# Score matmuls of 256 columns instead of 512, and the masked rows' weight tiles 192 bytes further on in SBUF

## The chip, the cores and the metric

The kernel runs on one core of a Trainium2 chip. The metric is the device time of one execution in microseconds (us). One microsecond has 1000 ns, in which gaps between instructions are given.

## What is computed

One layer of attention over a graph of 4096 nodes with 256 features, fp32 throughout, then a residual and a layer norm. `adj` is a dense 4096 x 4096 mask.

```python
x_bar = jnp.mean(x, axis=0, keepdims=True)
lQ = masked_x @ Wlq
lK = x @ Wlk
lV = x @ Wlv + blv
gQ = masked_x @ Wgq
gK = x_bar @ Wgk
gV = x_bar @ Wgv + bgv
es = masked_x @ Wes
eV = masked_x @ Wev + bev
local_scores = jnp.where(adj_matrix, lQ @ lK.T * scale, jnp.float32(-1000000000.0))
global_scores = gQ @ gK.T * scale
max_score = jnp.maximum(jnp.max(local_scores, axis=1, keepdims=True), jnp.maximum(global_scores, es))
le = jnp.exp(local_scores - max_score)
ge = jnp.exp(global_scores - max_score)
ee = jnp.exp(es - max_score)
denom = jnp.sum(le, axis=-1, keepdims=True) + ge + ee
res = le / denom @ lV + ge / denom * gV + ee / denom * eV
x_recon = jnp.maximum(res, masked_x)
...
x = _layernorm(x + x_recon, axis=-1)
```

## The kernel before

**Tiles and blocks.** The 4096 query rows are 32 tiles of 128 rows, taken in 16 pairs (`i`, with `par` 0 or 1). The 4096 keys are 8 blocks of 512 (`j` or `g`, 0 to 7). A first stage of some 65 us makes the keys `kt_hi`, `kt_lo` and the values `val` for all nodes, and they stay in SBUF. Pairs 2 to 14 run in a loop on every engine; the others are written out.

**Three passes.** Every fp32 product is made of three matmuls in the type fp32r, of operands split into a high and a low part: high x high, high x low, low x high. `three_passes` (lines 488 to 490) issues them, so all large matmuls of the profile have these three lines. Each matmul has its own weight load (PEld in the profile).

**A slot** is one block of the steady state on TensorE (PE). First the scores of the tile's block `j` (`scores`, line 582): 128 masked rows (weights `mt_hi`, `mt_lo`) against 512 keys (moving `kt_hi`, `kt_lo`), over two chunks `cc` of 128 features: 6 matmuls of 512 columns into one PSUM bank. Then the values of a block `g` that lies six blocks back (`weigh_values`): the exponentials of 512 keys as weights (`pt_hi`, `pt_lo`, 4 slices of 128), moving `val` of 256 columns: 12 matmuls. At `j` = 6 come six more, of 258 columns (`self_values`: moving `we_hi`, `we_lo`, weights `mt_hi`, `mt_lo`).

**The other engines.** VectorE (DVE) adds the mask to the scores of a block (L887), and after `j` = 7 takes the row maximum (L895). ScalarE (ACT) makes the exponentials in four pieces (L711). DVE turns 32 x 32 squares (L918), and DMAs on SyncE's queue take them to DRAM and back, which completes the transpose. ACT rounds them to `pt_hi` (L722), DVE makes `pt_lo` (L925), and `pt_ready` releases the weight loads of `weigh_values`. GpSimd (POOL) makes the mask's addend. The order on each engine is written out in its `slot` function; nothing reorders it.

**Places in SBUF.** Tensors lie in each partition in the order of the `sb(...)` calls, each at a multiple of 32 bytes. `kt_hi`, `kt_lo`, `val` come first, then small ones and `we_hi`, `we_lo`, then `m_in`, `mt_hi0`, `mt_hi1`, `mt_lo0`, `mt_lo1` (1024 bytes each), then the two `score` buffers of 16384 bytes (the first stage's buffers, `xs_hi`, `xs_lo`, `wv_hi`, `wv_lo` and others, lie in the same space before them), then `tops` (2 x 64 bytes), `parts` (2 x 32), `own`, ..., `pt_hi`, `pt_lo`.

What matters below is how far the weights of a matmul lie from its moving operand, taken modulo 1024 bytes. It follows from the sizes of the tensors between them; a slice of 128 columns of weights is 512 bytes long, so two numbers stand for each kind:

| matmuls | columns | weights, moving | distance mod 1024, before | after |
|---|---|---|---|---|
| values | 256 | `pt_hi` `pt_lo`, `val` | 832 and 320 | 832 and 320 |
| scores | 512, then 2 x 256 | `mt_hi` `mt_lo`, `kt_hi` `kt_lo` | 640 and 128 | 832 and 320 |
| first stage's values | 256 | `xs_hi` `xs_lo`, `wv_hi` `wv_lo` | 0 and 512 | 0 and 512 |

Of the kernel before, what the change touches and what calls it, by code (L numbers as in the profile page):

```python
# [6 lines left out]
F32 = mybir.dt.float32  # L7
# [5 lines left out]
P = 128  # L13
N = 4096
D = 256
C = D // P
TILES = N // P
PAIRS = TILES // 2
KEYS = 512
BLOCKS = N // KEYS  # L20
SUB = KEYS // P
EDGES = (0, 2, 4, 6, 8)
PIECES = len(EDGES) - 1
# [17 lines left out]
S_BANK, T_BANK, O_BANK, M_BANK, E_BANK = 0, 0, 4, 6, 6  # L41
FIRST_T_BANK = 5
S_BANKS = 4
# [12 lines left out]
def at_least(engine, semaphore, value):  # L56

    if not isinstance(value, int) or value > 0:
        engine.wait_ge(semaphore, value)
# [51 lines left out]
def gnn_resnorm(nc, x, adj, masked_x, wlq, wlk, wlv, blv, wgq, wgk, wgv, bgv, wes, wev, bev, out):  # L111
# [15 lines left out]
    with ExitStack() as ctx:  # L127
        def sb(name, shape, dt, where=ctx):
            return where.enter_context(nc.sbuf_tensor(name, shape, dt))
# [5 lines left out]
        kt_hi = sb("kt_hi", [P, C, N], F32R)  # L135
        kt_lo = sb("kt_lo", [P, C, N], F32R)
# [12 lines left out]
        minus_half = small[:, 15:16]  # L149
        adj_in = sb("adj_in", [P, N], U8)  # L150
        m_in = sb("m_in", [P, C, 2, P], F32)
        mt_hi = [sb(f"mt_hi{k}", [P, C, P], F32R) for k in range(2)]
        mt_lo = [sb(f"mt_lo{k}", [P, C, P], F32R) for k in range(2)]

# [20 lines left out]
        xmean = sb("xmean", [P, C, P], F32, prep)  # L175
        prep.close()
        score = [sb(f"score{k}", [P, N], F32) for k in range(2)]
        tops = [sb(f"tops{k}", [P, 2 + BLOCKS], F32) for k in range(2)]
        parts = [sb(f"parts{k}", [P, PIECES + 2], F32) for k in range(2)]
        own = sb("own", [P, D], F32)  # L180
        by_gv = sb("by_gv", [P, D], F32)
        by_bev = sb("by_bev", [P, D], F32)
# [7 lines left out]
        ps = ctx.enter_context(nc.psum_tensor("ps", [P, 8, KEYS], F32))  # L190
# [294 lines left out]
        def _(pe):  # L485
            def three_passes(o, w_hi, w_lo, m_hi, m_lo, start, stop):

                pe.matmul(o, w_hi, m_hi, start=start, stop=False, skip_group_check=True)  # L488
                pe.matmul(o, w_hi, m_lo, start=False, stop=False, skip_group_check=True)  # L489
                return pe.matmul(o, w_lo, m_hi, start=False, stop=stop, skip_group_check=True)  # L490
# [10 lines left out]
            for _ in range(WARM_UP):  # L501
                last = pe.transpose(ps[:, O_BANK, 0:P], ident[:], ident[:])  # L502
# [46 lines left out]
            for r in range(C):  # L549
                for cc in range(C):  # L550
                    last = pe.matmul(ps[:, M_BANK + r, 0:D], wk_t[:, cc, r * P:(r + 1) * P],
                                     wq_t[:, cc, :], start=(cc == 0), stop=(cc == C - 1))
# [29 lines left out]
            def scores(i, par, j):  # L582
                s = 2 * BLOCKS * i + BLOCKS * par + j
                if j == 0:
                    pe.wait_ge(mt_split, 2 * i + par + 1)
                if isinstance(i, int) and i == 0 and par == 0:
                    pe.wait_ge(k_split, j + 1)
                at_least(pe, s_masked, s + 1 - S_BANKS)
                for cc in range(C):
                    block_keys = slice(j * KEYS, (j + 1) * KEYS)  # L590
                    last = three_passes(ps[:, S_BANK + j % S_BANKS, :], mt_hi[par][:, cc, :],
                                        mt_lo[par][:, cc, :], kt_hi[:, cc, block_keys],
                                        kt_lo[:, cc, block_keys], cc == 0, cc == C - 1)
                last.then_inc(s_ready, 1)

            def transpose_weights(i, par, g):
# [37 lines left out]
            def slot(i, par, j):  # L634
                if exists(i):
                    scores(i, par, j)
                ti, tpar, g = behind(i, par, j, SPLIT_LAG)
                by_pe = exists(ti) and by_tensor_engine(ti, tpar, g)
                if by_pe and not (is_first(ti, tpar) and g > 0):
                    transpose_weights(ti, tpar, g)  # L640
                vi, vpar, vg = behind(i, par, j, VALUE_LAG)
                if exists(vi):
                    weigh_values(vi, vpar, vg)
                if by_pe and is_first(ti, tpar) and g > 0:
                    transpose_weights(ti, tpar, g)
                if isinstance(i, int) and i == 0 and par == 0:
                    global_key(j)
                if j == 6 and exists(i):
                    self_values(i, par)
# [463 lines left out]
```

## Time and profile before

| | |
|---|---|
| time, median of 3 runs | 819.66 us (818.82 to 819.75) |
| the profiled execution: its time, its span | 821.08 us, 819.3 us |
| PE, PEld, DVE, ACT, POOL busy in the span | 803.5, 727.1, 658.8, 339.3, 254.5 us |
| DMA engines' share, traffic over the span | 70.9%, 210 GB/s |
| mean granted TensorE clock | 0.994 of full |

The span runs from the first to the last instruction. A matmul's busy time reaches into the next one, since matmuls are pipelined. What a matmul costs in a stream is therefore the gap from its start to the start of the next, which the timeline gives; differences of two rows, divided by the number of matmuls between them, are used throughout. "PEld" is the weight load, which runs beside the matmul before.

### The profile page before, as it was taken

What the parts mean: (1) busy time and instruction counts of PE and PEld (TensorE: products, weight loads), DVE (VectorE), ACT (ScalarE), POOL (GpSimd) and SP (SyncE); (2) the same over time, 40 slices, a digit from 0 to 9 for tenths busy, and PEclk for the clock granted to TensorE, in tenths of its full rate; (3) what the DMA queues carried; (4) which work ended last, traced back from release to release, by engine and by line L of the source; (5) the groups of instructions that cost most, each with busy time, mean ns of one, the idle gap of its engine ahead of it and who ended that gap; (6) DMA issues with size and microseconds to landing.
All of it is one profiled execution on the core that took longest, in us unless ns stands there. A gap on an engine that the chain in (4) does not pass through costs nothing.

```text
span 819.3 us, 16980 instructions
## 1 busy us (share of the span) xinstructions
PE 803.5 (98%) x5206; PEld 727.1 (89%) x5206; DVE 658.8 (80%) x1383; ACT 339.3 (41%) x594; POOL 254.5 (31%) x295
## 2 busy tenths in 40 slices
PE   7999999999999999999999999999999999999995
PEld 7897899999999999999999999998999999999985
DVE  3777878888888888888888888888888888888874
ACT  2441533344444443344444433344444433344451
POOL 0004233333332333333332333333332233333310
PEclk9999999999999999999999999999999999999998
DMA  7212587787878688786868788776877788787843
GB/s 225 77 51 52 180 252 233 224 245 218 228 205 245 198 254 247 225 236 214 230 206 243 200 248 250 224 240 215 228 211 233 212 236 250 231 239 223 253 121 115
DMA packets 154405, 172.42 MB, mean 210 GB/s; under 512 B 46992, under 2 KB 130064, under 8 KB 154384
## 3 DMA queue, kind: packets, MB, share of 16 engines
q1 hardware_dynamic: 154384, 172.15, 70.9%
q8 instruction: 11, 0.18, 0.1%
q14 instruction: 10, 0.08, 0.0%
HBM read 101.84 MB, written 70.25 MB: 210 GB/s over the span
## 4 chain that ended last, share of the span: by engine, by line
PE 93%; DVE 3%; DMA 2%; issue 1%; ACT 1%; SPq 1%; POOL 0%; POOLq 0%; DVEq 0%; ACTq 0%
PE ps L488 31%; PE ps L490 30%; PE ps L489 30%; DMA spare<-turned 1%; PE ps L510 1%; SPq L345 1%; DVE turned L918 0%; DVE v_sum L804 0%; PE ps L502 0%; DMA score<-spare 0%; DVE score L887 0%; ACT val L676 0%; ACT score L711 0%; PE ps L577 0%; ACT xs_hi L671 0%
## 5 line engine op out<-in xcount | busy, mean ns | idle before, releaser
L722 ACT ACTIVATE pt_hi<-score 128x512 fp32r<-128x512 f32 x252 | 158.7, 631 | 332.6 <-PE ps L490 290.3
L428 POOL TENSOR_SCALAR score<-adj_in 128x1024 f32<-128x1024 uint8 x128 | 135.8, 1061 | 513.3 <-DVE pt_lo L925 409.0
L488 PE MATMUL ps<-val,pt_hi 128*128 128x256 f32 x1024 | 287.2, 280 | 4.9 <-DVE pt_lo L925 4.7
L490 PE MATMUL ps<-val,pt_lo 128*128 128x256 f32 x1024 | 285.8, 279 | 0.0
L489 PE MATMUL ps<-val,pt_hi 128*128 128x256 f32 x1024 | 285.2, 278 | 0.0
L887 DVE CUSTOM_DVE_ANT_0 score<-ps,score 128x512 f32<-128x512 f32 x256 | 173.8, 680 | 89.7 <-PE ps L490 88.0
L488 PEld LDWEIGHTS ps<-val,pt_hi 128*128 128x128 f32 x1024 | 193.0, 188 | 18.0 <-DVE pt_lo L925 7.0
L489 PEld LDWEIGHTS ps<-val,pt_hi 128*128 128x128 f32 x1024 | 194.2, 190 | 10.3
L488 PE MATMUL ps<-kt_hi,mt_hi 128*128 128x512 f32 x512 | 202.9, 396 | 0.2 <-DVE mt_lo L768 0.2
L490 PE MATMUL ps<-kt_hi,mt_lo 128*128 128x512 f32 x512 | 202.3, 395 | 0.0
L489 PE MATMUL ps<-kt_lo,mt_hi 128*128 128x512 f32 x512 | 201.5, 394 | 0.0
L490 PEld LDWEIGHTS ps<-val,pt_lo 128*128 128x128 f32 x1024 | 193.0, 188 | 0.0
L925 DVE TENSOR_TENSOR pt_lo<-score,pt_hi 128x512 fp32r<-128x512 f32 x252 | 185.6, 737 | 8.1 <-ACT pt_hi L722 7.9
L918 DVE STREAM_TRANSPOSE turned<-score 128x1024 f32<-128x1024 f32 x126 | 156.2, 1239 | 21.1 <-ACT score L711 21.1
L711 ACT ACTIVATE score<-score,small 128x1024 f32<-128x1024 f32 x128 | 145.6, 1138 | 0.0
L490 PEld LDWEIGHTS ps<-kt_hi,mt_lo 128*128 128x128 f32 x512 | 96.2, 188 | 22.8
L488 PEld LDWEIGHTS ps<-kt_hi,mt_hi 128*128 128x128 f32 x512 | 96.2, 188 | 12.5 <-DVE mt_lo L768 0.7
L489 PEld LDWEIGHTS ps<-kt_lo,mt_hi 128*128 128x128 f32 x512 | 96.8, 189 | 11.7
L708 ACT ACTIVATE parts<-tops,small 128x2 f32<-128x2 f32 x32 | 9.4, 295 | 90.5 <-DVE small L895 90.5
L439 POOL TENSOR_SCALAR by_bev<-bev_all,parts 128x256 f32<-128x256 f32 x32 | 40.4, 1264 | 0.0
L437 POOL TENSOR_SCALAR by_gv<-gv,parts 128x256 f32<-128x256 f32 x32 | 30.0, 938 | 13.8 <-ACT parts L708 11.0
L444 POOL TENSOR_TENSOR by_gv<-by_gv,by_bev 128x256 f32<-128x256 f32 x32 | 23.6, 737 | 4.4
(98 smaller groups left out, 576.5 us busy)
## 6 DMA issues: line engine op xcount, KB each, us to landing
spare<-turned SPq DMA_DIRECT2D x126, 512.0 KB, 4.2
score<-spare SPq DMA_DIRECT2D x504, 128.0 KB, 3.6
adj_in<-in_adj_dram SPq DMA_DIRECT2D x64, 256.0 KB, 3.4
x_in<-in_x_dram SPq DMA_DIRECT2D x8, 512.0 KB, 3.5
m_in<-in_L_gnn_masked_x_dram SPq DMA_DIRECT2D x64, 64.0 KB, 2.8
fin_in<-in_L_gnn_masked_x_dram SPq DMA_DIRECT2D x32, 128.0 KB, 2.2
fin_in<-in_x_dram SPq DMA_DIRECT2D x32, 128.0 KB, 4.2
out_dram<-y SPq DMA_DIRECT2D x32, 128.0 KB, 2.9
```

The costliest lines, as they stand in the source:

```text
L428: gp.tensor_scalar(score[par][:, cols], adj_in[:, cols], -1.0, MASKED, ALU.add, ALU.mult).then_inc(bias_ready, 1)
L437: gp.tensor_scalar(by_gv[:], gv[:], parts[par][:, PIECES:PIECES + 1], None, ALU.mult).then_inc(gv_scaled, 1)
L439: gp.tensor_scalar(by_bev[:], bev_all[:], parts[par][:, PIECES + 1:PIECES + 2], None, ALU.mult).then_inc(bev_scaled, 1)
L444: gp.tensor_tensor(by_gv[:], by_gv[:], by_bev[:], ALU.add).then_inc(shared_ready, 1)
L488: pe.matmul(o, w_hi, m_hi, start=start, stop=False, skip_group_check=True)
L489: pe.matmul(o, w_hi, m_lo, start=False, stop=False, skip_group_check=True)
L490: return pe.matmul(o, w_lo, m_hi, start=False, stop=stop, skip_group_check=True)
L711: act.activation(score[par][:, cols], score[par][:, cols], ACT.Exp, bias=neg_max[par][:], accum_out=parts[par][:, piece:piece + 1]).then_i ...
L722: act.activation(by_squares(pt_hi[g % 2][:]), transposed(i, par, g, by_tensor_engine(i, par, g)), ACT.Copy).then_inc(pt_hi_ready, 1)
L887: dve.tensor_tensor_reduce(mine, ps[:, S_BANK + j % S_BANKS, :], mine, 1.0, LOWEST, ALU.add, ALU.max, tops[par][:, 2 + j:3 + j]).then_inc( ...
L918: dve.transpose(turned[:, piece].rearrange("p b (k q) -> p k b q", q=B), score[par][:, piece_keys(piece)].rearrange("p (k b q) -> p k b q" ...
L925: dve.tensor_tensor(by_squares(pt_lo[g % 2][:]), transposed(i, par, g, by_tensor_engine(i, par, g)), by_squares(pt_hi[g % 2][:].bitcast(F32)),
```

## The change

`scores` issues the block's scores as two halves of 256 columns, each with its six matmuls, one after the other, into the two halves of the same bank; the semaphore `s_ready` is still raised once, behind the last. Of 6 matmuls and 6 weight loads there are then 12 and 12. `tops` and `parts` are allocated ahead of `mt_hi` instead of behind `score`, so that `mt_hi`, `mt_lo`, the first stage's buffers and `score` lie 192 bytes further on; `own` and all behind it, `pt_hi` and `pt_lo` among them, stay where they were.

```diff
         m_in = sb("m_in", [P, C, 2, P], F32)
+        tops = [sb(f"tops{k}", [P, 2 + BLOCKS], F32) for k in range(2)]
+        parts = [sb(f"parts{k}", [P, PIECES + 2], F32) for k in range(2)]
         mt_hi = [sb(f"mt_hi{k}", [P, C, P], F32R) for k in range(2)]
...
         score = [sb(f"score{k}", [P, N], F32) for k in range(2)]
-        tops = [sb(f"tops{k}", [P, 2 + BLOCKS], F32) for k in range(2)]
-        parts = [sb(f"parts{k}", [P, PIECES + 2], F32) for k in range(2)]
...
-                for cc in range(C):
-                    block_keys = slice(j * KEYS, (j + 1) * KEYS)
-                    last = three_passes(ps[:, S_BANK + j % S_BANKS, :], mt_hi[par][:, cc, :],
-                                        mt_lo[par][:, cc, :], kt_hi[:, cc, block_keys],
-                                        kt_lo[:, cc, block_keys], cc == 0, cc == C - 1)
+                for h in range(KEYS // D):
+                    some_keys = slice(j * KEYS + h * D, j * KEYS + (h + 1) * D)
+                    for cc in range(C):
+                        last = three_passes(ps[:, S_BANK + j % S_BANKS, h * D:(h + 1) * D],
+                                            mt_hi[par][:, cc, :], mt_lo[par][:, cc, :],
+                                            kt_hi[:, cc, some_keys], kt_lo[:, cc, some_keys], cc == 0,
+                                            cc == C - 1)
```

The order of PE around one block's scores in the loop, before (a tile with `par` 0; the last matmul of one block's values, the scores, the first of the next block's values):

```order
L490 MATMUL ps<-val,pt_lo0 128x256
L59 REGISTER_ALU
L488 MATMUL ps<-kt_hi,mt_hi0 128x512
L489 MATMUL ps<-kt_lo,mt_hi0 128x512
L490 MATMUL ps<-kt_hi,mt_lo0 128x512
L488 MATMUL ps<-kt_hi,mt_hi0 128x512
L489 MATMUL ps<-kt_lo,mt_hi0 128x512
L490 MATMUL ps<-kt_hi,mt_lo0 128x512
L609 REGISTER_ALU
L488 MATMUL ps<-val,pt_hi1 128x256
```

The scores of the same place on PE now, from the first to the last:

```order
L488 MATMUL ps<-kt_hi,mt_hi0 128x256
L489 MATMUL ps<-kt_lo,mt_hi0 128x256
L490 MATMUL ps<-kt_hi,mt_lo0 128x256
L488 MATMUL ps<-kt_hi,mt_hi0 128x256
L489 MATMUL ps<-kt_lo,mt_hi0 128x256
L490 MATMUL ps<-kt_hi,mt_lo0 128x256
L488 MATMUL ps<-kt_hi,mt_hi0 128x256
L489 MATMUL ps<-kt_lo,mt_hi0 128x256
L490 MATMUL ps<-kt_hi,mt_lo0 128x256
L488 MATMUL ps<-kt_hi,mt_hi0 128x256
L489 MATMUL ps<-kt_lo,mt_hi0 128x256
L490 MATMUL ps<-kt_hi,mt_lo0 128x256
```

Twelve matmuls of 256 columns stand where six of 512 stood, so that a whole block is 24 matmuls of 256 columns. Nothing else moves on PE; on DVE, ACT, POOL and SyncE the order is unchanged (only line numbers behind the edit grow by two).

## Rows read from the trace of the kernel before

**Rows 1.** The page: busy us of each engine, share of the span, instructions.
```profile
PE 803.5 (98%) x5206; PEld 727.1 (89%) x5206; DVE 658.8 (80%) x1383; ACT 339.3 (41%) x594; POOL 254.5 (31%) x295
```
**Rows 2.** The page: the chain that ended last, by engine.
```profile
PE 93%; DVE 3%; DMA 2%; issue 1%; ACT 1%; SPq 1%; POOL 0%; POOLq 0%; DVEq 0%; ACTq 0%
```
**Rows 3.** Windows: busy us of PE, PEld, DVE, ACT, POOL; clock; DMA share.
```profile
92.00:782.00 690.00, 690.00 (x4509) 626.24 (x4507) 574.11 (x1238) 293.32 (x512) 237.00 (x268) 1.00 0.77 228
```
**Rows 4.** Timeline of PE, one block: start us, duration, line, operation.
```profile
402.76 0.40 PE L488 MATMUL ps<-kt_hi,mt_hi 128*128 128x512 f32 x1
...
404.15 0.28 PE L488 MATMUL ps<-val,pt_hi 128*128 128x256 f32 x1
...
405.56 0.40 PE L488 MATMUL ps<-kt_hi,mt_hi 128*128 128x512 f32 x1
```
**Rows 5.** Timeline of PE, another block, 15 us later.
```profile
417.48 0.39 PE L488 MATMUL ps<-kt_hi,mt_hi 128*128 128x512 f32 x1
...
418.88 0.28 PE L488 MATMUL ps<-val,pt_hi 128*128 128x256 f32 x1
419.00 0.28 PE L489 MATMUL ps<-val,pt_hi 128*128 128x256 f32 x1
...
420.13 0.28 PE L490 MATMUL ps<-val,pt_lo 128*128 128x256 f32 x1
420.25 0.39 PE L488 MATMUL ps<-kt_hi,mt_hi 128*128 128x512 f32 x1
```
**Rows 6.** Timeline of the weight loads (PEld) at block 1 of a tile.
```profile
444.04 0.19 PEld L490 LDWEIGHTS ps<-kt_hi,mt_lo 128*128 128x128 f32 x1
444.33 0.19 PEld L488 LDWEIGHTS ps<-val,pt_hi 128*128 128x128 f32 x1
```
**Rows 7.** Timeline of PE from that place on, to a pair behind the first of rows 4.
```profile
444.62 0.28 PE L489 MATMUL ps<-val,pt_hi 128*128 128x256 f32 x1
...
445.80 0.28 PE L490 MATMUL ps<-val,pt_lo 128*128 128x256 f32 x1
...
448.72 0.40 PE L488 MATMUL ps<-kt_hi,mt_hi 128*128 128x512 f32 x1
```
**Rows 8.** Timeline of PE, the six matmuls of 258 columns and what follows.
```profile
413.98 0.28 PE L488 MATMUL ps<-we_hi,mt_hi 128*128 128x258 f32 x1
...
414.71 0.41 PE L488 MATMUL ps<-kt_hi,mt_hi 128*128 128x512 f32 x1
```
**Rows 9.** Timeline of PE in the first stage, its values of 256 columns.
```profile
28.59 0.28 PE L490 MATMUL ps<-wv_hi,xs_lo 128*128 128x256 f32 x1
...
30.39 0.28 PE L490 MATMUL ps<-wv_hi,xs_lo 128*128 128x256 f32 x1
```
**Rows 10.** Timeline of PE at the end, where values alone run between waits.
```profile
786.57 0.39 PE L488 MATMUL ps<-val,pt_hi 128*128 128x256 f32 x1
...
788.86 0.28 PE L488 MATMUL ps<-val,pt_hi 128*128 128x256 f32 x1
...
789.80 0.28 PE L490 MATMUL ps<-val,pt_lo 128*128 128x256 f32 x1
...
805.30 0.39 PE L488 MATMUL ps<-val,pt_hi 128*128 128x256 f32 x1
```
**Rows 11.** Timeline of PE: the first matmul of the values at block 7.
```profile
438.96 0.28 PE L488 MATMUL ps<-val,pt_hi 128*128 128x256 f32 x1
```
**Rows 12.** Timeline of DVE: the low parts that block 1's values wait for.
```profile
443.59 0.69 DVE L925 TENSOR_TENSOR pt_lo<-score,pt_hi 128x512 fp32r<-128x512 f32 x1
```
**Rows 13.** Timeline of PE, scores alone: 42 of them from the first row on.
```profile
77.75 0.39 PE L488 MATMUL ps<-kt_hi,mt_hi 128*128 128x512 f32 x1
...
87.52 0.60 PE L602 MATMUL ps<-ident,score 128*128 128x128 f32 x4
```
**Rows 14.** Timeline of PE: the same place of a tile, 15 pairs apart.
```profile
92.89 0.39 PE L488 MATMUL ps<-kt_hi,mt_hi 128*128 128x512 f32 x1
...
782.19 0.39 PE L488 MATMUL ps<-kt_hi,mt_hi 128*128 128x512 f32 x1
```

## The prediction, made before the changed kernel ran

> **What bounds the kernel.** I read the page first. PE is busy 803.5 of 819.3 us [rows 1], and the chain that ended last runs over PE for 93% of the span [rows 2]. The windows say where: from 92 to 782 us PE is busy every microsecond at the full granted clock, while DVE has 574 of 690 us and the DMA engines 77% [rows 3]. So in 690 us of the 819 nothing counts but how closely PE's matmuls follow one another, and a wait of another engine counts only where PE has none today. The next view is therefore PE's timeline, and in it the gaps between starts, not the durations.
>
> The reader is to see that equal matmuls do not cost the same. In one block six score matmuls take 404.15 − 402.76 = 1.39 us (232 ns each) and twelve value matmuls 405.56 − 404.15 = 1.41 us (118 ns each): 2.80 us [rows 4]. In a block 15 us later the scores take 1.40 us (233 ns) and the values 1.37, with ten gaps in 1.13 us between the second and the last: 113 ns each; the block takes 2.77 us [rows 5]. Same operands, same clock, two levels. I call them the 113 and the 118 level.
>
> What switches them shows in the trace too. At block 1 of a tile with `par` 0 the weight load of the first value matmul starts 0.29 us behind the load before it [rows 6]; loads start one matmul apart, which is 0.23 us between matmuls of 512 columns [rows 4], so it waited some 0.06 us, for `pt_lo`. PE loses nothing, since the matmul of 512 columns still runs, but the values behind it come at 118 ns (10 gaps from 444.62 to 445.80) [rows 7], and stay so until the matmuls of 258 columns five blocks on; 413.98 is that place one pair earlier, and behind it the values run at 113 [rows 8, 5]. A pair repeats after 448.72 − 402.76 = 45.96 us [rows 4, 7]; the 118 level lasts from about 444.6 − 46.0 = 398.6 to 414.0, a third of it. Fifteen such pairs make the 689.3 us between the same place of tile 1 and of tile 31 [rows 14].
>
> A third level stands in the first stage: value matmuls of the same 256 columns at 120 ns (15 gaps in 1.80 us) [rows 9]. Their weights lie a distance of 0 or 512 from the moving operand; those of the values 832 or 320. That the distance is what separates 120 from 113 and 118 is an inference from these two kinds.
>
> **What the change does, and what it costs.** It removes 6 x 256 = 1536 matmuls of 512 columns and adds 3072 of 256, with as many weight loads; no wait, semaphore or DMA is added, and `s_ready` still comes at the end of the block's last score matmul. So the price is twice the gap of a 256-column score matmul less the gap of a 512-column one. The latter is 232 to 233 ns [rows 4, 5], and 9.77 us / 42 = 233 where scores run alone [rows 13]. The former is not in the trace. Bounds: 113 below (the shortest gap of any 256-column matmul of this type) [rows 5], 120 above [rows 9]. That is 226.6 to 240 for the pair, from 6 ns less to 7 ns more, so a gain or a loss of some 10 us over 1536.
>
> Between the bounds I go by the row that it is nearest to. With the move of 192 bytes the scores' weights lie 832 and 320 from the keys, the very two distances of the values, with the same columns, the same order of passes and the same type. I take the value matmuls: 113.3 ns (1.13 us over ten gaps is 113, and the 24 gaps must end up on either level). The move without the halves, or the halves without the move, would have no such neighbour.
>
> A rule of the Trainium skill speaks against the halves: "TensorE: Matmul & The Clock Gate", section "Back-to-back issue gap", gives a warm gap of N/2.4 + 2.5 ns, a fixed cost per matmul; by it, as an estimate from that page, two halves cost 2.5 ns more than one whole, 3.8 us in all, and the time would be near 823.5. The rows do not show its gaps: it would have 109 and 216 ns where they have 113 to 120 and 232.
>
> Which of the two levels? Once a block is 24 like matmuls, what can move PE off a level is a late weight load or the 258-column matmuls. At the end of the kernel values run alone, with these distances, and restart after waits ten times from 786.57 to 805.30. Eight of them settle at 113 ns after four or five matmuls; the ones of 788.40 and 805.30 stay at 118 (8 gaps in 0.94 us from 788.86) [rows 10]. The 258-column matmuls lead back to 113 today [rows 8, 5]. So I take the 113 level throughout as the likeliest, at about even chance, since a pair has three or four such entries (0.8 x 0.8 x 0.8 = 0.5).
>
> **The sum.** A pair has 16 blocks of 24 gaps of 113.3 ns, 43.51 us, and twice the 258-column matmuls, 0.73 us each [rows 8], unchanged: 44.97 us. What hides PE's waits today grows thinner. From the first value matmul of block 7 at 438.96 to the weight load of block 1 at 444.33 the chain mask, row maximum, exponential, turn, mask, `pt_lo` (ended 443.59 + 0.69 = 444.28) takes 5.37 us [rows 6, 11, 12]. PE will reach that weight load after 47 gaps, 5.33 us, and a 256-column matmul no longer covers a late load: a stall of 0.04 us in each tile with `par` 0, next to nothing in the other. So 45.01 us, 0.95 less than 45.96; 15 pairs give −14.25 us. Scores alone, 84 of 233 ns before 92 us, give 84 x 6 ns = −0.5. The waits at the end belong to other chains and stay. Of DVE's, ACT's and POOL's work nothing is added, and DVE's 574 us fit into 676 (85%). The moved `score`, `tops` and `parts` change no size or count of a transfer; I cost that at nothing, and cover is PE's stream itself.
>
> Sum: −14.7 us against the profiled execution's 821.08, that is 806.4. It lies 1.4 above the median, so I predict 805.0, and 802 to 809 for this case by itself.
>
> **Rivals.**
> - *Scores and values share both levels.* One kind of tile stays at 118, or a part of both, as today. Speaks for it: the wait at block 1 that switches the level today stays, and becomes a stall. Each block at 118 costs 24 x 4.5 = 0.11 us. With today's third, 5.5 blocks of a pair, 0.59 us x 15 = 8.9: 813.9. With one tile of two, 8 blocks, 818. Range 809 to 818.
> - *The 118 level throughout: slower.* Place: the entry behind the 258-column matmuls, whose weights move with `mt_hi`, so that today's way back to 113 need not hold. If both tiles enter at 118 nothing in the stream leads back, and as PE then comes later to block 1 than `pt_lo`, no wait stirs it. 16 x 24 x 117.8 ns = 45.24, with 1.46 46.70 us: +0.74 a pair, +11 in all, 831. It decides from 9.5 blocks of 16 at 118 on: there the gain of 0.95 is used up. Against it: eight restarts of ten.
> - *120 ns for the score halves.* If not the distance but the weight tiles matter: the 258-column matmuls have the same weights and 0.73 / 6 = 122 ns [rows 8]. 1536 x 7.5 = +11.5: 831; with the values drawn along, 24 x 120 a block, 843.
> - *A fixed cost per matmul: slower.* At the 118 level a value matmul takes 117.5 ns (1.41 us / 12) and half a score matmul 116 [rows 4]: 1.5 ns for each of 3072, with the values' levels as now, is 4.6 us, 824.3. Against it: at 113 the 256-column matmul is cheaper than the half [rows 5]. This is the kind of cost of which the Trainium skill's page above, "TensorE: Matmul & The Clock Gate", speaks; its figure gave 823.5.
> - *Nothing*: the halves at half the price of the wholes, levels as now: 819.7.
>
> **Chances and range.** 113 throughout 0.48; both levels 0.24; 118 throughout 0.11; 120 for scores 0.06; a fixed cost 0.05; nothing 0.06. A measurement of this kernel tells about 0.2% (1.6 us) from no change. Faster 0.72, within it 0.06, slower 0.22. The first two cases and the two around the old time lie in 802 to 825 and hold 0.83; the rest at 831 and above is left out.
>
> **What would show it.** The timeline of PE: 113 or 114 ns between all starts of a block, scores and values alike, a block in 2.72 us, a pair in 45.0. PE's instructions 6742 instead of 5206, weight loads alike. The list of waits: new ones of PE's weight load for `pt_lo` at block 1, some 15 of 40 ns; long ones would mean that DVE's chain has become the bound. I am wrong if the score halves show 118 to 120, if values leave 113 where they have it today, or if PE waits at block 1 for more than 0.2 us a tile.

## The result: 1.5% slower

The changed kernel takes 831.12 us (median of 4 runs, 830.42 to 832.01) against 819.7 us (818.82 to 820.71) on the same chip: ratio 1.0151, 95% interval 1.0138 to 1.0164. 805.0 was forecast, with faster at 0.72. The time is that of the rival "the 118 level throughout", to which 0.11 was given.

**The profile after.** The page's engine row, and then the windows of the steady stretch (columns: length, busy us and instructions of PE, PEld, DVE, ACT, POOL, then granted clock, DMA share, GB/s), answer to [rows 1, 3].

```profile
PE 812.6 (98%) x6742; PEld 804.4 (97%) x6742; DVE 661.0 (80%) x1383; ACT 339.8 (41%) x594; POOL 255.3 (31%) x295
```

```profile
92.00:792.00 700.00, 700.00 (x5952) 700.00 (x5951) 575.41 (x1238) 293.57 (x511) 237.97 (x268) 1.00 0.81 225
```

The list of PE's waits has as its largest entry (total us, times, longest)

```profile
PE ps L488 <- DVE pt_lo L927: 5.4, 5, 2.7
```

and none at block 1 of a tile (in the kernel before, the same entry has 4.7 us in 5 waits, the longest 2.4). PE is still busy in every microsecond of the stretch at the full clock, and DVE, ACT and POOL do what they did. New is that the weight loads, PEld, are busy throughout too (626 of 690 us before). That is not the loss: in the version with 64 bytes below, whose matmuls keep to 113.3 ns, they are busy in 500.00 of the 500 us from 200 to 700. So the loss lies in the gaps between matmuls. The timeline of PE shows an ordinary block (start us, duration, line, operation): the first score matmul, the first value matmul, the next block's first score matmul.

```profile
404.48 0.28 PE L488 MATMUL ps<-kt_hi,mt_hi 128*128 128x256 f32 x1
...
405.89 0.28 PE L488 MATMUL ps<-val,pt_hi 128*128 128x256 f32 x1
...
407.31 0.28 PE L488 MATMUL ps<-kt_hi,mt_hi 128*128 128x256 f32 x1
```

Twelve score matmuls take 405.89 − 404.48 = 1.41 us, twelve value matmuls 1.42: 117.8 ns each, 2.83 us a block. Before, a block took 2.80 at its worst and 2.77 at its best [rows 4, 5]. This holds for all blocks of 29 of the 30 tiles that run values and scores in turn behind the first. The other tile shows the forecast block. It enters behind the 258-column matmuls at 116.22 and leaves at 138.70:

```profile
116.22 0.28 PE L488 MATMUL ps<-we_hi,mt_hi 128*128 128x258 f32 x1
...
116.94 0.28 PE L488 MATMUL ps<-kt_hi,mt_hi 128*128 128x256 f32 x1
...
118.30 0.28 PE L488 MATMUL ps<-val,pt_hi 128*128 128x256 f32 x1
...
119.66 0.28 PE L488 MATMUL ps<-kt_hi,mt_hi 128*128 128x256 f32 x1
...
138.70 0.28 PE L488 MATMUL ps<-we_hi,mt_hi 128*128 128x258 f32 x1
...
139.41 0.28 PE L488 MATMUL ps<-kt_hi,mt_hi 128*128 128x256 f32 x1
...
140.82 0.28 PE L488 MATMUL ps<-val,pt_hi 128*128 128x256 f32 x1
```

Scores and values of that tile take 1.36 us each, 113.3 ns a matmul, a block 2.72. Behind the next 258-column matmuls scores take 140.82 − 139.41 = 1.41 us again. So one program, with the same operands and the same clock, can keep either level for a whole tile: 22.48 us at the one, 23.33 at the other (from one group of 258-column matmuls to the next). Two tiles at 117.8 make 46.65 us against 45.96 before. The thirty tiles between the same places as in [rows 14], the first scores behind the 258-column matmuls, are the sum:

```profile
93.61 0.28 PE L488 MATMUL ps<-kt_hi,mt_hi 128*128 128x256 f32 x1
...
792.55 0.28 PE L488 MATMUL ps<-kt_hi,mt_hi 128*128 128x256 f32 x1
```

They take 792.55 − 93.61 = 698.94 us against 689.30, 9.64 more. What lies ahead of them is 0.72 us longer, what follows 0.67 shorter. That is the profiled executions' 830.77 − 821.08 = +9.7 us.

What had to be explained is therefore not the two prices but the choice between them.

### The profile page after: what moved, and what is told of

Same layout as the page of the kernel before. It is cut to its first block, busy times and chain, and to the rows that moved or that the text cites. A ratio compares the mean times of both kernels' runs of the same rounds, so it can differ in the third digit from the quotient of the medians.

```text
span 829.0 us, 20052 instructions
## 1 busy us (share of the span) xinstructions
PE 812.6 (98%) x6742; PEld 804.4 (97%) x6742; DVE 661.0 (80%) x1383; ACT 339.8 (41%) x594; POOL 255.3 (31%) x295
## 4 chain that ended last, share of the span: by engine, by line
PE 93%; DVE 3%; DMA 2%; ACT 1%; issue 1%; SPq 1%; POOL 0%; POOLq 0%; DVEq 0%; ACTq 0%
PE ps L488 31%; PE ps L490 30%; PE ps L489 30%; DMA spare<-turned 1%; PE ps L510 1%; SPq L345 1%; DVE turned L920 0%; DVE v_sum L806 0%; PE ps L502 0%; DMA score<-spare 0%; DVE score L889 0%; ACT val L678 0%; ACT score L713 0%; PE ps L577 0%; ACT xs_hi L673 0%
## 5 line engine op out<-in xcount | busy, mean ns | idle before, releaser
L488 PE MATMUL ps<-kt_hi,mt_hi 128*128 128x256 f32 x1024 | 287.9, 281 | 0.2 <-DVE mt_lo L770 0.2
L489 PE MATMUL ps<-kt_lo,mt_hi 128*128 128x256 f32 x1024 | 287.4, 281 | 0.0
L490 PE MATMUL ps<-kt_hi,mt_lo 128*128 128x256 f32 x1024 | 287.4, 281 | 0.0
L490 PEld LDWEIGHTS ps<-kt_hi,mt_lo 128*128 128x128 f32 x1024 | 196.2, 192 | 0.0
L490 PEld LDWEIGHTS ps<-val,pt_lo 128*128 128x128 f32 x1024 | 196.2, 192 | 0.0
L488 PEld LDWEIGHTS ps<-kt_hi,mt_hi 128*128 128x128 f32 x1024 | 192.2, 188 | 0.7 <-DVE mt_lo L770 0.7
L489 PEld LDWEIGHTS ps<-kt_lo,mt_hi 128*128 128x128 f32 x1024 | 192.4, 188 | 0.0
L437 POOL TENSOR_SCALAR by_gv<-gv,parts 128x256 f32<-128x256 f32 x32 | 30.0, 938 | 14.3 <-ACT parts L710 11.4
```

Source lines behind the costliest of these rows:

```text
L437: gp.tensor_scalar(by_gv[:], gv[:], parts[par][:, PIECES:PIECES + 1], None, ALU.mult).then_inc(gv_scaled, 1)
```

## The experiments

The distances below are those of the weights from the moving operand, mod 1024 bytes, as in the table of "Places in SBUF". "Wide" is a score matmul of 512 columns, "narrow" one of 256.

**One part of the change alone.** First the halves without the move:

```diff
         m_in = sb("m_in", [P, C, 2, P], F32)
-        tops = [sb(f"tops{k}", [P, 2 + BLOCKS], F32) for k in range(2)]
-        parts = [sb(f"parts{k}", [P, PIECES + 2], F32) for k in range(2)]
...
         score = [sb(f"score{k}", [P, N], F32) for k in range(2)]
+        tops = [sb(f"tops{k}", [P, 2 + BLOCKS], F32) for k in range(2)]
+        parts = [sb(f"parts{k}", [P, PIECES + 2], F32) for k in range(2)]
```

> The halves without the move: the scores' weights lie 640 and 128 from the keys, as before. If the distance is what sets the price (distance theory), the score halves leave the 113 and 118 ns of the changed kernel; by the 258-column matmuls with the same weights they would come at about 120 ns, and the time is 831 to 843 us. If the distance plays no part and only the way in which a tile is entered does (entry theory), gaps are 113 or 118 ns and the time 805 to 831 us. If a 256-column score matmul simply costs 118 ns beside its weight load (price theory), it is the changed kernel again, 831 us.

821.73 us (820.46 to 822.95, 10 runs) against 817.9 on that chip, ratio 1.0038 [1.0026, 1.0051]. The timeline of one block, scores, values, next scores:

```profile
418.59 0.28 PE L488 MATMUL ps<-kt_hi,mt_hi 128*128 128x256 f32 x1
...
420.00 0.28 PE L488 MATMUL ps<-val,pt_hi 128*128 128x256 f32 x1
...
421.37 0.28 PE L488 MATMUL ps<-kt_hi,mt_hi 128*128 128x256 f32 x1
```

Scores take 1.41 us (the twelve gaps lie between 112 and 124 ns, mean 117.9), values 1.37 (113.8), in every tile; only the block behind the 258-column matmuls is some 0.02 us longer. The halves by themselves cost little, because the values gain what the scores lose. Then the move without the halves (the loop of the change put back to 512 columns):

```diff
-                for h in range(KEYS // D):
-                    some_keys = slice(j * KEYS + h * D, j * KEYS + (h + 1) * D)
...
+                for cc in range(C):
+                    block_keys = slice(j * KEYS, (j + 1) * KEYS)
...
```

> The move of 192 bytes without the halves, scores of 512 columns. Price theory and entry theory: the gap of a 512-column score matmul stays at 232 to 233 ns and the values run at 113 and 118 as before in some other shares, 810 to 825 us. Distance theory: the gap of the 512-column matmuls changes too, by several ns, which is 1536 x 5 ns = 8 us or more.

817.83 us (815.6 to 818.11, 10 runs), ratio 0.9993 [0.9981, 1.0005]. In the profiled execution wide scores take 1.395 us, and the third of each pair that ran its values at 118 before is gone: values take 1.365 us in all tiles but the first, which stays at 118. Its thirty tiles are 4.9 us shorter than those of the kernel before. The medians show no such gain: the profiled execution took 815.6 us here, 2.2 below the median, and 821.08 before, 1.4 above it. How often the 118 level comes in other executions of either kernel is not shown. By the medians each part alone is nearly free; only together do they cost 1.5%.

**Where the level comes from.** The 258-column matmuls were moved between scores and values of block 6, so that the next scores follow values.

```diff
+                if j == 6 and exists(i):
+                    self_values(i, par)
                 if exists(vi):
                     weigh_values(vi, vpar, vg)
-                if j == 6 and exists(i):
-                    self_values(i, par)
```

> The changed kernel with the six 258-column matmuls between the scores and the values of block 6 instead of behind both. Nothing else differs. Entry theory: the tiles are entered otherwise, and at least some of them run at another level than in the changed kernel, where 1 tile of 30 runs at 113 ns; each tile that goes over to 113 takes off 0.86 us (8 blocks of 24 gaps of 4.5 ns), all of them 25 us. Price theory: 831 us, no tile at 113.

832.63 us (one run), all blocks of 29 tiles at 117.8, and those of the first tile behind its waits. Their place is not it. Next, PE was made to wait in each tile ahead of the values of block 7, so that it restarts, as it does at the end of the kernel, from where the 0.8 was taken [rows 10].

```diff
+                if j == 7 and exists(i) and exists(vi):
+                    pe.wait_ge(s_masked, 2 * BLOCKS * i + BLOCKS * par + BLOCKS)
                 if exists(vi):
                     weigh_values(vi, vpar, vg)
```

> The changed kernel with one more wait: TensorE waits at block 7 of each tile until VectorE has masked that block's scores, about 1 us, and then goes on with the same operands. Entry theory: by the ten restarts at the end of the kernel before, eight tiles of ten go on at 113 ns until their 258-column matmuls, block time 2.72 us; 30 waits of 1 us less 24 x 0.86 us make about 840 us. Price theory: every block stays at 2.83 us and the time is 831 + 30 = 861 us.

867.98 us (one run). The list of PE's waits shows the added one (total us, times, longest):

```profile
PE ps L488 <- DVE tops L891: 29.0, 31, 1.0
```

After it, one tile of 30 settled at 113.3 ns and 29 at 117.8. The values directly behind the wait are at 117.8 already, before any score follows: 10 gaps in 145.16 − 143.98 = 1.18 us.

```profile
143.76 0.38 PE L488 MATMUL ps<-val,pt_hi 128*128 128x256 f32 x1 [0.90 <-DVE tops L891]
143.98 0.28 PE L489 MATMUL ps<-val,pt_hi 128*128 128x256 f32 x1
...
145.16 0.28 PE L490 MATMUL ps<-val,pt_lo 128*128 128x256 f32 x1
```

The odds of eight in ten did not carry over to this place in the program, and this is the assumption on which the forecast stood. They held at their own place: at the end of the changed kernel, where values run alone, eight restarts of eleven settle at 113 again. The waits in the loop are all 0.90 or 0.98 us long, so its thirty tiles repeat one course of events and are hardly thirty independent draws. A tile takes 24.50 or 24.57 us, 1.2 more than without the wait; hence a time 7 us above the price theory's 861.

**Leading the stream back.** Since wide scores at the moved place were followed by values at 113 in all tiles but the first, one block of each tile, the first behind the 258-column matmuls, was made wide again.

```diff
+                if j == 7:
+                    for cc in range(C):
+                        block_keys = slice(j * KEYS, (j + 1) * KEYS)
...
+                else:
                     for h in range(KEYS // D):
```

> The changed kernel, but the scores of block 7, the first block behind the 258-column matmuls of each tile, are computed in 512 columns as before; the other seven blocks stay in halves. Theory 1 (a stretch of like 256-column matmuls keeps the level that it enters, 113.3 or 117.8 ns, and the 258-column matmuls throw it to 117.8; scores of 512 columns throw it back to 113): values of block 7 at 113 to 114 ns, and the seven blocks behind them at 113.3 in both halves and values, 2.720 us a block. A tile then takes 23.327 - 7 x 0.107 - 0.057 = 22.52 us, and 29 tiles give back 29 x 0.806 = 23.4 us: 807 to 808 us. Theory 2 (117.8 ns is simply the price of narrow scores with the weights at this distance): only block 7 gains, its values 12 x 4.5 ns = 0.054 us, 30 times: 829 to 830 us, and the other blocks stay at 2.827 us. Theory 3 (any wide block gives one block of 113 and the level is lost again within the next narrow block): about 826 to 828 us.

810.89 us (810.11 to 811.73, 6 runs) against 820.0: ratio 0.9892 [0.9871, 0.9913], **faster than both kernels**. The timeline from the wide block on:

```profile
409.11 0.40 PE L488 MATMUL ps<-kt_hi,mt_hi 128*128 128x512 f32 x1
...
410.51 0.28 PE L488 MATMUL ps<-val,pt_hi 128*128 128x256 f32 x1
...
411.88 0.28 PE L488 MATMUL ps<-kt_hi,mt_hi 128*128 128x256 f32 x1
...
413.24 0.28 PE L488 MATMUL ps<-val,pt_hi 128*128 128x256 f32 x1
...
414.60 0.28 PE L488 MATMUL ps<-kt_hi,mt_hi 128*128 128x256 f32 x1
```

Wide scores 1.40, their values 1.37, and from then on 1.36 and 1.36 to the tile's end. Nothing differs in the narrow blocks from the changed kernel but what ran before them. To see that it is the wide block and not its place, block 3 was taken instead (`if j == 3`).

> The changed kernel with the scores of block 3 of each tile, not of block 7, in 512 columns. Theory 1 (a level is kept until something throws it; the wide block throws it to 113): blocks 7, 0, 1 and 2 at 117.8 ns (2.827 us), values of block 3 and all of blocks 4, 5 and 6 at 113.3 (2.720 us). A tile takes 23.327 - 0.057 - 3 x 0.107 = 22.95 us; 29 tiles give back 29 x 0.378 = 11 us: 819 to 821 us. Theory 2 (117.8 is the price): as for the wide block 7, 829 to 830 us, blocks 4 to 6 at 2.827 us.

822.98 us (one run), 2 us above the expected time, with the expected 22.95 us a tile. The timeline of one tile: a narrow block ahead of the wide one, the wide one, a narrow one behind it.

```profile
423.38 0.28 PE L488 MATMUL ps<-kt_hi,mt_hi 128*128 128x256 f32 x1
...
424.80 0.28 PE L488 MATMUL ps<-val,pt_hi 128*128 128x256 f32 x1
...
426.21 0.39 PE L488 MATMUL ps<-kt_hi,mt_hi 128*128 128x512 f32 x1
...
427.61 0.28 PE L488 MATMUL ps<-val,pt_hi 128*128 128x256 f32 x1
428.98 0.28 PE L488 MATMUL ps<-kt_hi,mt_hi 128*128 128x256 f32 x1
...
430.34 0.28 PE L488 MATMUL ps<-val,pt_hi 128*128 128x256 f32 x1
```

The block ahead takes 426.21 − 423.38 = 2.83 us, the scores behind 430.34 − 428.98 = 1.36. Blocks 7, 0, 1, 2 of every tile are at 117.8, blocks 4, 5, 6 at 113.3. Last, one wide block in one tile alone (`if j == 7 and isinstance(i, int) and i == 1 and par == 1`).

> The changed kernel with the scores of block 7 in 512 columns in one tile alone, the fourth (pair 1, second tile). Theory 1 with the fall put on the 258-column matmuls: from that block to the next 258-column matmuls 113.3 ns, then 117.8 again in all later tiles: one tile gains 0.8 us, about 830 us. Theory 1 without it (only the start of the stage decides the level, and what is once at 113 stays there over the 258-column matmuls): 27 later tiles gain 0.806 us each, 21.8 us: about 809 us. Theory 2 (117.8 is the price): 831 us with one block of values at 113.

833.47 us (one run): the values behind that block and the seven blocks after it run at 113.3, and from the next 258-column matmuls on all later tiles are at 117.8. The time lies 3 us above the expected 830, but not in the thirty tiles, which take what they take in the changed kernel. So the level is kept within a tile, the wide block led to 113.3 wherever it stood in these three runs, and the 258-column matmuls, where narrow scores follow them, led to 117.8 in all tiles but one. That one, the changed kernel's tile at 116.22, shows that more than the program decides: in this run the instructions up to there are the same, and the tile was entered at 117.8. The theory that 117.8 is simply the price of narrow scores falls with these three.

**The distance.** Fewer of the small tensors were put ahead, or more bytes, with all scores narrow. It is the weights of the scores that this moves; their moving operand stays. First only the maxima, 128 bytes:

```diff
-        parts = [sb(f"parts{k}", [P, PIECES + 2], F32) for k in range(2)]
...
         score = [sb(f"score{k}", [P, N], F32) for k in range(2)]
+        parts = [sb(f"parts{k}", [P, PIECES + 2], F32) for k in range(2)]
```

> The changed kernel with only the maxima (128 bytes) ahead of the masked rows' buffers, and the sums behind the scores' buffers as before: the moving operand of the scores lies 128 bytes further on than before, not 192, so that scores and values stand at different distances (768 or 256 for scores, 832 or 320 for values). Theory 1 (a level is kept only where scores and values stand at one distance; at another distance the narrow scores are uneven and throw the values back to 113, as they did without the move): values at 113.3 to 114, scores at 117 to 118, about 2.78 us a block: 820 to 823 us. Rival (narrow scores fall to 117.8 whatever the distance, once the buffers have been moved at all): 831 us, blocks at 2.827. Rival (at 256 bytes the scores are at 120 ns like the first stage's values): scores 1.44 us, block 2.80: 824 to 827 us.

838.81 us (838.68 to 839.4, 4 runs), ratio 1.0234 [1.0206, 1.0262]: outside all three expected times. One block:

```profile
417.15 0.28 PE L488 MATMUL ps<-kt_hi,mt_hi 128*128 128x256 f32 x1
...
418.59 0.28 PE L488 MATMUL ps<-val,pt_hi 128*128 128x256 f32 x1
...
420.00 0.28 PE L488 MATMUL ps<-kt_hi,mt_hi 128*128 128x256 f32 x1
```

Scores 1.44 us (119.8 ns), as the last rival had it, but the values stay at 1.41. Then one tensor alone ahead, 64 bytes, and, in the second diff, 32 bytes more than the change, 224:

```diff
-        tops = [sb(f"tops{k}", [P, 2 + BLOCKS], F32) for k in range(2)]
-        parts = [sb(f"parts{k}", [P, PIECES + 2], F32) for k in range(2)]
+        tops = [sb("tops0", [P, 2 + BLOCKS], F32)]
...
         score = [sb(f"score{k}", [P, N], F32) for k in range(2)]
+        tops.append(sb("tops1", [P, 2 + BLOCKS], F32))
+        parts = [sb(f"parts{k}", [P, PIECES + 2], F32) for k in range(2)]
```

```diff
         parts = [sb(f"parts{k}", [P, PIECES + 2], F32) for k in range(2)]
+        spare_room = sb("spare_room", [P, 8], F32)
```

> The changed kernel with one of the four small tensors ahead of the masked rows' buffers: they lie 64 bytes further on than before, and scores stand at 704 and 192, values at 832 and 320. Theory 1 (levels are kept only where scores and values stand at one distance): no tile in which scores and values both run at 113.3 or both at 117.8; scores between 117 and 120, values 113.8 to 118, blocks of 2.78 to 2.86 us: 820 to 840 us. Rival (every halved version of a moved layout falls to 117.8): blocks of 2.827, 831 us.

> The changed kernel with 32 bytes more ahead of the masked rows' buffers: scores stand at 864 and 352, values at 832 and 320, 32 apart. Theory 1 in its narrow form (only an equal distance keeps a level): scores and values have unlike prices, and the values leave 117.8 as they do at 640 and 128: 818 to 826 us. Theory 1 in a wide form (a range of distances shares both levels): 117.8 in 29 of 30 tiles, 831 us.

64 bytes: 810.02 us (one run), against everything expected of it, with no wide block at all. 224 bytes: 837.7 us (one run), scores and values both at 118 to 119 and uneven, outside both expected times. The expectation has its distances wrong: the 32 bytes push `own` and all behind it on as well, `pt_hi` and `pt_lo` among them, so the values stand at 864 and 352 too, and it is a second pair of equal distances. My theory that a level is kept only at equal distances falls with the first run, where scores at 704 and 192 keep 113.3 beside values at 832 and 320; and the second shows that equal distances need not give 113.3 or 117.8. Three more runs asked whether it is the distance at all, or the place. First the 64-byte version with 32 bytes more ahead of every buffer:

```diff
+        first_room = sb("first_room", [P, 8], F32)
         kt_hi = sb("kt_hi", [P, C, N], F32R)
```

> The version moved by 64 bytes instead of 192 (all blocks in halves), with 32 bytes more at the very front, so that every buffer lies 32 bytes further on and every distance is as it was: scores 704 and 192, values 832 and 320. Theory (the distance of the weights from the moving operand decides the gaps): the same pattern as with 64 alone, first block behind the 258-column matmuls 1.411 + 1.378 us, then 1.360 and 1.360, tiles of 22.55 and 22.59 us: 809 to 811 us. Rival (the place of the buffers itself decides, so that 32 bytes change it as they did from 192 to 224): another pattern, and 815 to 840 us.

809.06 us (808.41 to 811.36, 5 runs) against 819.1: ratio 0.9888 [0.9873, 0.9904]. The timeline from the 258-column matmuls on:

```profile
409.12 0.28 PE L490 MATMUL ps<-kt_hi,mt_hi 128*128 128x256 f32 x1
...
410.53 0.28 PE L490 MATMUL ps<-val,pt_hi 128*128 128x256 f32 x1
...
411.91 0.28 PE L490 MATMUL ps<-kt_hi,mt_hi 128*128 128x256 f32 x1
...
413.27 0.28 PE L490 MATMUL ps<-val,pt_hi 128*128 128x256 f32 x1
```

The first scores still take 1.41 us; then the stream finds 113.3 by itself (1.38, 1.36), in every tile but the first, where it takes a block more. All places differ by 32 bytes, and the pattern is that of the 64-byte version, tile for tile within 0.1 us. Then the small tensors at the very front, and between keys and values (the diffs show where they went; they are gone from ahead of `mt_hi`):

```diff
+        tops = [sb(f"tops{k}", [P, 2 + BLOCKS], F32) for k in range(2)]
+        parts = [sb(f"parts{k}", [P, PIECES + 2], F32) for k in range(2)]
         kt_hi = sb("kt_hi", [P, C, N], F32R)
```

```diff
+        tops = [sb(f"tops{k}", [P, 2 + BLOCKS], F32) for k in range(2)]
+        parts = [sb(f"parts{k}", [P, PIECES + 2], F32) for k in range(2)]
         val = sb("val", [P, N // P, 2 * D], F32R)
```

> The changed kernel with the four small tensors at the very front: keys, values and masked rows all lie 192 bytes further on, the weights of the values not. Scores stand at 640 and 128 as before the change, values now at 640 and 128 too. Theory (the pair of distances decides, and equal distances keep either level): each tile is at 113.3 or at 117.8 ns throughout, as in the changed kernel, so tiles of 22.48 or 23.33 us and 807 to 831 us, with no uneven scores. Rival (narrow scores at 640 and 128 have a price of their own, 117.9, whatever the values do): scores uneven at 1.415 us a block, values 1.365: 821 to 823 us.

> The changed kernel with the four small tensors between keys and values: scores stand at 832 and 320 as in the changed kernel, values at 640 and 128. Theory (the pair decides): scores and values have changed roles against the version with halves alone, so the values are uneven at about 117.9 ns and the scores 113.8, 2.78 us a block: 820 to 824 us, no tile at 117.8 throughout. Rival (the scores' distance alone decides, 832 and 320 means 117.8): 831 us.

847.84 and 829.06 us (one run each). A block of each; first the front, then between:

```profile
412.38 0.28 PE L488 MATMUL ps<-kt_hi,mt_hi 128*128 128x256 f32 x1
...
413.82 0.28 PE L488 MATMUL ps<-val,pt_hi 128*128 128x256 f32 x1
...
415.26 0.28 PE L488 MATMUL ps<-kt_hi,mt_hi 128*128 128x256 f32 x1
```

```profile
423.57 0.28 PE L488 MATMUL ps<-kt_hi,mt_hi 128*128 128x256 f32 x1
...
424.96 0.28 PE L488 MATMUL ps<-val,pt_hi 128*128 128x256 f32 x1
...
426.39 0.28 PE L488 MATMUL ps<-kt_hi,mt_hi 128*128 128x256 f32 x1
```

At the front the matmuls take 1.44 us / 12 = 120.0 ns in all tiles but the first, which is uneven at 118 to 119: two equal distances, but neither 113.3 nor 117.8. Both expectations missed. Together:

| Distances of scores | of values | 12 scores, us | 12 values, us | time, us |
|---|---|---|---|---|
| 640, 128 (halves alone) | 832, 320 | 1.415 | 1.365 | 821.7 |
| 704, 192 (64 bytes) | 832, 320 | 1.360 | 1.360 | 810.0; 809.1 with all moved by 32 |
| 768, 256 (128 bytes) | 832, 320 | 1.437 | 1.416 | 838.8 |
| 832, 320 (the change) | 832, 320 | 1.414, one tile 1.360 | 1.414, one tile 1.360 | 831.1 |
| 864, 352 (224 bytes) | 864, 352 | 1.42 to 1.43 | 1.42 to 1.43 | 837.7 |
| 640, 128 (front) | 640, 128 | 1.440 | 1.440 | 847.8 |
| 832, 320 (between) | 640, 128 | 1.385 | 1.428 | 829.1 |

Three rows have equal distances and three different prices; the row with 64 bytes has unequal ones and 113.3 ns. The last row and the first have the same two distances with exchanged roles, and not the same gaps. So both distances matter, and which stream has which, and no simple rule (equal or unequal) fits. In the change and the last two rows `mt_hi`, `score` and `pt_hi` lie at the same places, and only keys, values and small tensors ahead of them are moved, so it is not the place of those three by itself. One more run on the move's part: nothing moved, block 7 wide, the others narrow (the kernel before with the loop of the wide-block version).

> The kernel before (nothing moved) with seven of eight blocks of scores in halves and block 7 in 512 columns. Theory 1 (narrow scores run at 113.3 ns only where their distance mod 1024 is that of the values; at 640 and 128 they took 117.9 and threw the values back to 113.8 by themselves): seven blocks of 2.78 us and one of 2.76, so 819 to 822 us, like halves alone, and the wide block brings nothing. Rival (one wide block a tile is the whole remedy, and the move has no part in it): the seven blocks at 2.720 us, 808 to 812 us.

821.53 us (820.29 to 824.23, 10 runs), ratio 1.0042 [1.0027, 1.0058], like the halves alone. A wide block has nothing to lead back to where the narrow scores do not keep 113.

**The end of the faster version.** Its steady stretch is 22.8 us shorter than the changed kernel's (the last 258-column matmuls start at 769.02, not 791.84), but its span only 19.1. PE's timeline at the end (idle time and releaser in brackets) and the window behind it show what took 3.7 back:

```profile
799.12 0.58 PE L488 MATMUL ps<-val,pt_hi 128*128 128x256 f32 x1 [4.21 <-DVE pt_lo L934]
799.50 0.41 PE L489 MATMUL ps<-val,pt_hi 128*128 128x256 f32 x1
799.72 0.41 PE L490 MATMUL ps<-val,pt_lo 128*128 128x256 f32 x1
```

```profile
798.90:804.90 6.00, 5.49 (x24) 5.20 (x24) 2.67 (x9) 0.00 (x0) 0.00 (x0) 0.53 0.06 22
```

PE stood 4.21 us (2.7 in the changed kernel), the granted clock fell to its lower level of 1.2 GHz, and the last 24 matmuls came 0.21 us apart. A version with work in that stall:

```diff
+                if is_last(i, par) and g == 6:
+                    for _ in range(32):
+                        pe.transpose(ps[:, S_BANK + 3, 0:P], ident[:], ident[:])
                 pe.wait_ge(pt_ready, u + 1)
```

> The version with block 7 in 512 columns, and 32 transposes of the constant square more in the last tile, ahead of TensorE's wait for block 6's weights; nobody reads what they write. In the version without them TensorE stood 4.21 us there, the granted clock fell to 0.50 and the last 24 value matmuls took 0.213 us each. Theory (the end of that version gives back part of its gain through this stall and the clock behind it): clock 1.00 at the end, 24 matmuls at 0.118 us, 24 x 0.095 = 2.3 us less: 808 to 809 us. Rival (the end is set by the chain of transfers alone, and the clock falls anyway): 811 us.

808.63 us (807.77 to 809.52, 6 runs) against 818.05: ratio 0.988 [0.9859, 0.9902]. The same place of its timeline, the added transposes first:

```profile
794.09 3.66 PE L620 MATMUL ps<-ident 128*128 128x128 f32 x32
797.67 0.38 PE L488 MATMUL ps<-val,pt_hi 128*128 128x256 f32 x1
797.89 0.29 PE L489 MATMUL ps<-val,pt_hi 128*128 128x256 f32 x1
798.02 0.28 PE L490 MATMUL ps<-val,pt_lo 128*128 128x256 f32 x1
```

Behind the first, the last matmuls come 0.11 to 0.13 us apart again, and from the start of the last 258-column matmuls to the end of the span it takes 806.0 − 768.4 = 37.6 us instead of 809.9 − 769.0 = 40.9. So the trace bears the theory out. The times do not by themselves: the two versions were timed in different series, and the intervals of their ratios, 0.9892 and 0.988, overlap. The 64-byte version (0.9888 with 32 bytes more) lies in the same place, with no wide block and nothing added; these three are the best.

## Why the prediction was wrong, step by step

- *What bounds the kernel*: right. 9.64 of the 9.7 us are in the gaps between matmuls, in the stretch where PE is never idle; the waits for `pt_lo` at the end grew from 4.7 to 5.4 us in total.
- *The price of a 256-column score matmul*: the two values taken from the value matmuls beside the same distances held, 113.3 and 117.8 ns, and no tile of the changed kernel kept a gap between them. That equal distances give equal prices was partly luck, though: equal distances gave 118 to 119 and 120.0 ns in other layouts, and unequal ones 113.3.
- *The level*: **the step that failed**. "I take the 113 level throughout as the likeliest", at 0.8 for each entry, rested on ten restarts at the end of the kernel before. In the changed kernel 1 tile of 30 entered at 113.3, and with a restart added, 1 of 30: the level is 117.8, 4.5 ns more for each of 24 gaps of a block. The number came from a stretch where values run alone, and there it held again (eight of eleven); behind the 258-column matmuls in the loop the entry leads to 117.8.
- *"The 258-column matmuls lead back to 113 today"* [rows 5, 8]: true of the kernel before, but it was read as theirs for good. With the move they lead to 117.8, and wide scores, which left the values at 118 for five blocks before [rows 7], now lead to 113 (but in the first tile of the move alone). The rival named the reason (their weights move with `mt_hi`) and was given 0.11.
- *The rival "the 118 level throughout"*: 46.70 us a pair and 831 against 46.65 and 831.12. Its limit of 9.5 blocks should read 8.8 (0.95 us at 0.108 a block). That no wait stirs the stream, since PE comes later than `pt_lo`, held too.
- *The sum at 113*: a pair of 45.01 us with a stall of 0.04 at block 1 in one tile of two. The wide-block version, which is at 113.3, shows pairs of 45.08 and that stall: a tile of 22.56 us beside one of 22.52. Two terms came out otherwise: the 84 scores alone cost 9.90 us, 117.8 ns each and 0.1 more than the 42 wide ones [rows 13], not 0.5 less; and the end did not stay as it was, 40.9 us from the last 258-column matmuls in the wide-block version against 37.8 before. So most of the forecast gain of 14.7 us was there to be had, not all: 64 bytes instead of 192 give 10.0 (819.1 to 809.1, with 32 bytes more), the wide block 9.1.
- *The rule of the Trainium skill* ("TensorE: Matmul & The Clock Gate", section "Back-to-back issue gap"): its 109 ns for 256 columns, which the section gives as the gap of a single matmul by itself, was shown by no steady stretch of any run (113.3 to 120.0). A fixed cost per matmul would also leave one price for one shape, and the changed kernel shows two. Its sign, a loss, was right here, at 3.8 of 11.4 us, and wrong for the 64-byte version.

**What stays open.** The runs show that the gaps of narrow matmuls depend on how far apart weights and moving operand lie, on both streams that alternate, and at some distances on what ran before. Why, no trace shows, nor whether 1024 bytes is the right modulus, which no run varies. Four layouts of the table were timed in a single run each. Nor was it found why restarts at the end settle at 113 about eight times in ten, and those ahead of block 7 one time in 30, or what let one tile of the changed kernel enter at 113.3.

## What to carry to other kernels

Where TensorE is never idle, read its gaps, not its durations, and count how many levels one shape of matmul shows: a second level means that a gain of some per cent may hang on where buffers lie. An odds figure for such a level belongs to the place in the program where it was counted, and not to another place. A change of layout is worth a scan over a few shifts of 32 or 64 bytes with everything else unchanged: here the same program took 810 to 839 us.

## What was unexpected of the hardware

Steady gaps of a 256-column matmul of this type lay between 113.3 and 120.0 ns at the full granted clock, by the distances of the operands and at some of them by what ran before: 847.8 against 809.1 us for one instruction stream. At 832 and 320 for both streams two levels each kept themselves through a tile of 22.5 to 23.3 us. At the end of the kernel, 4.2 us in which TensorE stood were followed by the lower clock, and the longest wait of 2.7 us in the changed kernel was not; but the kernel before, whose longest wait there was 2.4 us, shows a clock of 0.53 in its last matmuls too, so the length of one wait does not tell the two apart.
